# A message-passing layer on one core: first stage shared out differently, edge lists prepared in pieces, unread matmuls added

## The diff under test

- In groups 1 to 5 the second of the two copies of the transposes is done by VectorE. Three tiles' additions of `b_le` (two of group 11, the only one of group 12) go from GpSimd to VectorE.
- `sidx`, `dst_i` and `gt` are loaded for the first 14 units at first; the rest is loaded after the last stores. `slot` and `gt` are made in pieces: units 0 to 13 ahead of unit 0, the other 389 units in seven pieces of 56 units (224 columns), two steps each, one step per unit from unit 5.
- `aside` starts at unit 19 (was 4), and its count and flag move with it.
- TensorE does 8 matmuls of 512 columns, whose result nobody reads, after each of groups 8 to 12 and once after the first layer of unit 0.
- The two casts of raw values ahead of the loop come after group 12 (was 9) on ScalarE; the weight preparation on VectorE starts one step earlier.

```diff
-SPLIT = 9
+SPLIT = 12
-ASIDE = 4
-COUNT = 12
-OWN = 9
+ASIDE = 19
+COUNT = 27
+OWN = 8
+PART = 2 * GU
+PIECE = 8 * GU
+BEGIN = 5
+HALF = range(1, 6)
+THIRD = {11: (2, 3), 12: (0,)}
+WARM = 8
+PIECES = [(0, PART)] + [(u, min(u + PIECE, UNITS)) for u in range(PART, UNITS, PIECE)]
...
+            def more_indices(eng):
+                eng.wait_ge(s_z, 3)
+                for dst_ap, src_ap in others:
+                    eng.dma_start(dst_ap, src_ap).then_inc(s_j, 16)
...
+                for u0, u1 in PIECES:
+                    if u0 == PART:
+                        eng.wait_ge(s_j, 16 * len(others))
...
+                    link(eng, eng.tensor_copy(slot[:, lo:hi], dst_i[:, lo:hi]))
+                    last = eng.tensor_tensor(sv, bv, sv, ALU.subtract)
...
+                    last.then_inc(s_sl, 1)
+                    yield
+                    link(eng, eng.tensor_scalar(gt[:, lo:hi], gt[:, lo:hi], 0.0, 1.0, ALU.max, ALU.min))
+                    link(eng, eng.tensor_scalar(gt[:, lo:hi], gt[:, lo:hi], 0.01, None, ALU.add))
+                    yield
...
+                def half_copy(g):
+                    t, n = NODE_GROUPS[g]
+                    eng.wait_ge(s_t, g + 1)
+                    eng.tensor_copy(aggT[:, 1, t * P:(t + n) * P], bank[5 + 2 * (g % 2)][:, 0:n * P]).then_inc(s_ev, 1)
+
+                def some_rows(g):
+                    t, n = NODE_GROUPS[g]
+                    eng.wait_ge(s_bl, 16)
+                    eng.wait_ge(s_h, g + 1)
+                    for j in THIRD[g]:
+                        last = eng.tensor_tensor(x_sb[:, t + j, :], h[:, g % 2, j, :], ble[:, :], ALU.add)
+                    last.then_inc(s_hv, 1)
...
-                    for k in range(2):
+                    for k in range(1 if g in HALF else 2):
...
                     eng.wait_ge(s_o1, 16 * FIRST)
+                    a["more_indices"](eng)
...
+                        if u >= BEGIN:
+                            next(lists, None)
...
+                    def keep_busy(n):
+                        for _ in range(n):
+                            eng.matmul(LB[1][:, :], onr[:, :], onr[:, :].rearrange("p (a n) -> p a n", a=1)
+                                       .broadcast_to([P, 4, P]), start=True, stop=True)
+
+                    eng.wait_ge(a["s_m"], 6)
                     for g in b["tensor"](eng):
                         if g == FUSE:
                             a["fuse"](eng)
+                        if g > FUSE:
+                            keep_busy(WARM)
                     first_layer(0)
+                    keep_busy(WARM)
```

More of the change, by code:

```diff
@@ L110, in setup @@
             s_i = sem("s_i", c)
+            s_j = sem("s_j", c)
             s_m = sem("s_m", c)
@@ L129, in setup @@
             ]
+            C = 4 * PART
             edges = [
-                (dst_i[:, 0:FULL], dst_m), (dst_i[0:TAIL, FULL:TILES], dst[FULL * P:E][:, None]),
-                (sidx[:, 0:FULL], src_m), (sidx[0:TAIL, FULL:TILES], src[FULL * P:E][:, None]),
-                (gt[:, 0:FULL], pol_m), (gt[0:TAIL, FULL:TILES], pol[FULL * P:E][:, None]),
+                (sidx[:, 0:C], src_m[:, 0:C]), (dst_i[:, 0:C], dst_m[:, 0:C]), (gt[:, 0:C], pol_m[:, 0:C]),
                 (first_i[:, :], first[None, :].broadcast_to([P, GROUPS])),
+            ]
+            others = [
+                (dst_i[:, C:FULL], dst_m[:, C:FULL]), (dst_i[0:TAIL, FULL:TILES], dst[FULL * P:E][:, None]),
+                (gt[:, C:FULL], pol_m[:, C:FULL]), (gt[0:TAIL, FULL:TILES], pol[FULL * P:E][:, None]),
+                (sidx[:, C:FULL], src_m[:, C:FULL]), (sidx[0:TAIL, FULL:TILES], src[FULL * P:E][:, None]),
             ]
@@ L141, in indices @@
             def indices(eng):
-                eng.wait_ge(s_z, 3)
                 for dst_ap, src_ap in edges:
                     eng.dma_start(dst_ap, src_ap).then_inc(s_i, 16)
+            def more_indices(eng):
+                eng.wait_ge(s_z, 3)
+                for dst_ap, src_ap in others:
+                    eng.dma_start(dst_ap, src_ap).then_inc(s_j, 16)
             def gpsimd(eng):
@@ L212, in slots_and_gates @@
                 w = 4 * GU
-                m = FULL // w
-                sv = slot[:, 0:m * w].rearrange("p (g k) -> p g k", k=w)
-                bv = base[:, 0:m].rearrange("p (g k) -> p g k", k=1).broadcast_to([P, m, w])
                 eng.wait_ge(s_i, 16 * len(edges))
-                eng.tensor_copy(base[:, :], first_i[:, :])
-                link(eng, eng.tensor_copy(slot[:, :], dst_i[:, :]))
+                link(eng, eng.tensor_copy(base[:, :], first_i[:, :]))
                 link(eng, eng.tensor_scalar(base[:, :], base[:, :], float(TOP), None, ALU.min))
-                yield
                 eng.tensor_copy(base_i[:, :], base[0:1, :])
[L222 to L229, removed]
+                for u0, u1 in PIECES:
+                    if u0 == PART:
+                        eng.wait_ge(s_j, 16 * len(others))
+                    lo, mid, hi = 4 * u0, min(4 * u1, FULL // w * w), 4 * u1
+                    m = (mid - lo) // w
+                    sv = slot[:, lo:mid].rearrange("p (g k) -> p g k", k=w)
+                    bv = base[:, u0 // GU:u0 // GU + m].rearrange("p (g k) -> p g k", k=1).broadcast_to([P, m, w])
+                    link(eng, eng.tensor_copy(slot[:, lo:hi], dst_i[:, lo:hi]))
+                    last = eng.tensor_tensor(sv, bv, sv, ALU.subtract)
+                    if hi > mid:
+                        last = eng.tensor_scalar(slot[:, mid:hi], slot[:, mid:hi], -1.0,
+                                                 base[:, mid // w:mid // w + 1], ALU.mult, ALU.add)
+                    last.then_inc(s_sl, 1)
[3 more added lines that the diff above has]
+                    yield
             def aside(eng):
@@ L259, in flag @@
                 eng.tensor_copy(flag_i[:, :], bank[6][0:1, D:D + 1]).then_inc(s_fl, 1)
-            return {"weights": weights, "indices": indices, "gpsimd": gpsimd, "fuse": fuse, "count_bad": count_bad,
-                    "vector": vector, "edges": slots_and_gates, "aside": aside, "flag": flag, "s_i": s_i, "n_i": 16 * len(edges), "s_w": s_w,
+            return {"weights": weights, "indices": indices, "more_indices": more_indices, "gpsimd": gpsimd, "fuse": fuse, "count_bad": count_bad,
+                    "vector": vector, "edges": slots_and_gates, "aside": aside, "flag": flag, "s_i": s_i, "n_i": 16 * len(edges), "s_j": s_j, "n_j": 16 * len(others), "s_m": s_m, "s_w": s_w,
                     "n_w": 16 * len(loads)}
@@ L282, in nodes, with copied, added @@
             s_e = sem(f"s_e{tag}", c)
+            s_ev = sem(f"s_ev{tag}", c)
+            s_hv = sem(f"s_hv{tag}", c)
             s_id = sem(f"s_id{tag}", c)
+            def copied(eng, g):
+                eng.wait_ge(s_e, g + 1)
+                k = len([i for i in HALF if i <= g])
+                if k >= 1:
+                    eng.wait_ge(s_ev, k)
+            def added(eng, g):
+                eng.wait_ge(s_hb, sum(n - len(THIRD.get(i, ())) for i, (t, n) in enumerate(NODE_GROUPS) if i <= g))
+                k = len([i for i in THIRD if i <= g])
+                if k >= 1:
+                    eng.wait_ge(s_hv, k)
             def loads(eng):
@@ L295, in stores @@
                 for g, (t, n) in enumerate(NODE_GROUPS):
-                    eng.wait_ge(s_hb, g + 1)
+                    added(eng, g)
                     eng.dma_start(tables[t * P:(t + n) * P, :].rearrange("(t p) d -> p t d", p=P),
@@ L325, in vector @@
                         finish_group(s - 1)
+                    if s - 3 in HALF:
+                        half_copy(s - 3)
+                    if s - 3 in THIRD:
+                        some_rows(s - 3)
                     yield s
+                for g in range(G - 2, G):
+                    if g in THIRD:
+                        some_rows(g)
             def scalar(eng):
@@ L348, in scalar @@
                     if g >= 2:
-                        eng.wait_ge(s_hb, g - 1)
+                        added(eng, g - 2)
                         eng.wait_ge(s_t, g - 1)
@@ L372, in gpsimd @@
                     for j in range(n):
-                        last = eng.tensor_tensor(x_sb[:, t + j, :], h[:, g % 2, j, :], ble[:, :], ALU.add)
-                    last.then_inc(s_hb, 1)
+                        if j not in THIRD.get(g, ()):
+                            eng.tensor_tensor(x_sb[:, t + j, :], h[:, g % 2, j, :], ble[:, :], ALU.add).then_inc(s_hb, 1)
                     yield g
@@ L381, in tensor @@
                     if g >= 2:
-                        eng.wait_ge(s_e, g - 1)
+                        copied(eng, g - 2)
                     for j in range(n):
@@ L390, in nodes @@
             return {"loads": loads, "stores": stores, "vector": vector, "scalar": scalar, "gpsimd": gpsimd,
-                    "tensor": tensor, "h": h, "s_e": s_e, "s_hb": s_hb, "s_id": s_id}
```

(25 more changed lines are left out.)

## What the kernel has to compute

```python
h = maximum(layernorm(x), 0)                                   # per node, 256 features
e = relu(raw @ W_e1.T + b_e1) @ W_e2.T + b_e2                  # per edge
edge_emb = (e * (clip(polarity, 0, 1) + 0.01)) @ W_le.T + b_le
msg  = relu(h[src] + edge_emb)
aggr = segment_sum(msg, dst, 6250)
g = (h + aggr) @ W_g1.T + b_g1
out = x + relu(layernorm(g) * ln_g + ln_b) @ W_g2.T + b_g2
```

## Where the time went without the edit

| what | value |
|---|---|
| median of 3 runs | 2149.12 us (2147.61 to 2149.32) |
| profiled execution: time, span | 2149.62 us, 2147.9 us |
| PE, PEld busy | 98%, 92% |
| ACT, DVE, POOL busy | 98%, 95%, 75% |
| mean transfer rate | 163 GB/s |
| granted TensorE clock, 40 to 50, 50 to 60, 60 to 70 us | 0.78, 0.50, 0.87 |
| the same after 70 us, up to 2130 us | 1.00 |

### One profiled run, no edit

How to read it: one execution, slowest core, us unless ns; L and a number is a source line. 1 busy time by engine, 2 the same in 40 slices (tenths; PEclk the granted TensorE clock), 3 DMA queues, 4 the chain that set the end, 5 groups by cost and what they waited for, 6 DMA issues and landing times.

```text
span 2147.9 us, 48106 instructions
## 1 busy us (share of the span) xinstructions
PE 2099.8 (98%) x15528; PEld 1977.4 (92%) x15528; DVE 2046.4 (95%) x4094; ACT 2095.2 (98%) x4927; POOL 1615.2 (75%) x1679
## 2 busy tenths in 40 slices
PE   5899999999999999999999999999999999999997
PEld 4889999999999999999999999999999999999997
DVE  7999999999999999999999999999999999999996
ACT  7899999999999999999999999999999999999996
POOL 7777777777777777777777777777777777777774
PEclk9999999999999999999999999999999999999999
DMA  9655656665556666665666556665666556655652
GB/s 314 176 153 159 160 157 165 156 168 159 161 157 168 157 162 157 168 162 158 158 168 161 157 157 168 161 161 155 168 160 163 158 158 163 164 158 160 163 162 72
DMA packets 139635, 349.60 MB, mean 163 GB/s; under 512 B 35250, under 2 KB 61684, under 8 KB 139380
## 3 DMA queue, kind: packets, MB, share of 16 engines
q0 software_dynamic: 77376, 211.39, 35.3%
q1 hardware_dynamic: 62004, 135.08, 25.1%
HBM read 333.51 MB, written 12.82 MB: 161 GB/s over the span
## 4 chain that ended last, share of the span: by engine, by line
PE 88%; POOL 3%; DVE 3%; ACT 2%; issue 2%; DMA 1%; DVEq 0%; SPq 0%; ACTq 0%; POOLq 0%
PE bank L850 17%; PE bank L871 16%; PE bank L854 16%; PE bank L852 16%; PE bank L827 8%; PE bank L828 8%; PE bank L845 2%; PE bank L902 2%; PE bank L888 2%; POOL hx L583 2%; POOL x_sba L373 1%; DVE bank L705 1%; PE bank L895 1%; DVE hl L695 1%; DVE mhl L715 1%
## 5 line engine op out<-in xcount | busy, mean ns | idle before, releaser
L583 POOL DMA_INDIRECT hx<-gather_table,sidx x1612 | 1576.5, 978 | 493.9 <-issue 451.8
L850 PE MATMUL bank<-wcr,hh 128*128 128x256 f32 x3224 | 910.7, 282 | 3.1 <-ACT bank L599 0.8
L852 PE MATMUL bank<-wcr,hh 128*128 128x256 f32 x3224 | 900.9, 279 | 0.0
L854 PE MATMUL bank<-wcr,hl 128*128 128x256 f32 x3224 | 900.9, 279 | 0.0
L705 DVE SCALAR_TENSOR_TENSOR bank<-bank,gt,hx 128x256 f32<-128x256 f32 x1612 | 670.7, 480 | 5.4 <-DMA hx<-gather_table,sidx 4.8
L850 PEld LDWEIGHTS bank<-wcr,hh 128*128 128x128 f32 x3224 | 606.6, 188 | 41.9 <-issue 28.8
L852 PEld LDWEIGHTS bank<-wcr,hh 128*128 128x128 f32 x3224 | 606.5, 188 | 13.8
L854 PEld LDWEIGHTS bank<-wcr,hl 128*128 128x128 f32 x3224 | 606.6, 188 | 0.0
L715 DVE SCALAR_TENSOR_TENSOR mhl<-bank,mhl 128x512 fp32r<-128x512 f32 x806 | 519.3, 686 | 53.6 <-ACT mhl L606 41.2
L615 ACT ACTIVATE ha<-iota,slot 128x128 f32<-128x128 f32 x1612 | 546.3, 474 | 2.3 <-DVE slot L223 2.3
L695 DVE SCALAR_TENSOR_TENSOR hl<-bank,hh 128x512 fp32r<-128x512 f32 x806 | 514.9, 680 | 0.1
(11 more groups left out here) (100 smaller groups left out, 936.4 us busy)
## 6 DMA issues: line engine op xcount, KB each, us to landing
raw<-in_attrT SPq DMA_DIRECT2D x402, 256.0 KB
hx<-gather_table,sidx POOLq DMA_INDIRECT x1612
x_sba<-in_x SPq DMA_DIRECT2D x12, 512.0 KB, 8.8
gather_table<-x_sba SPq DMA_DIRECT2D x12, 512.0 KB, 7.6
xt<-in_x SPq DMA_DIRECT2D x48, 128.0 KB
out<-xt SPq DMA_DIRECT2D x48, 128.0 KB
dst_i<-in_dst_m SPq DMA_DIRECT2D x1, 805.5 KB
sidx<-in_src_m SPq DMA_DIRECT2D x1, 805.5 KB
```

What stands on the lines that cost most here:

```text
L583: eng.indirect_dma_start(out=hx[:, u % NX, j, :], out_offset=None, in_=tables, in_offset=bass.IndirectOffsetOnAxis(ap=sidx[:, t:t + 1], ax ...
L850: eng.matmul(o, hh[:, u % 2, k, e0:e0 + P], wcr[:, 0, k, :], start=False, stop=False, skip_group_check=seeded)
L852: eng.matmul(o, hh[:, u % 2, k, e0:e0 + P], wcr[:, 1, k, :], start=False, stop=False, skip_group_check=seeded)
L854: last = eng.matmul(o, hl[:, u % 2, k, e0:e0 + P], wcr[:, 0, k, :], start=False, stop=(j == 1 and k == 1), skip_group_check=seeded)
```

## Forecast, written ahead of the run

It took the road to the first gather (ScalarE's `h`, GpSimd's additions, last store, gathers) as the bound. 4 us gained and about 2.5 to 4 us given back were to make 2147 us, 8 times in 10 between 2142 and 2152.

## Timing with the edit

New time over old: 1.0024, so close to no change.

The changed kernel takes 2154.69 us (median of 16 runs, 2152.76 to 2159.01) against 2149.77 us for the kernel before (median of 16, 2147.61 to 2154.24). The ratio is 1.0024 with a 95% interval of 1.0016 to 1.0032: some 5 us slower. The profiled execution of the changed kernel took 2152.94 us, of which the profile covers 2151.1 us.

What follows compares the result with a forecast made beforehand.

Steps and rivals of the forecast that it cites:

- 4 us gained at the start: Before the loop: first gather 4.5 to 5.5 us earlier, about 1 us of it lost again, entered as 4 us gained.
- 2.5 to 4 us given back: Loop, units 5 to 18: added VectorE list work lengthens the units, entered in the sum as about 2.5 to 4 us.
- some 0.2 us of room in each unit: VectorE in the loop: extra work beyond some 0.2 us lengthens the unit, read from units of 4.91 and 5.62 us.
- 0.3 us net each: VectorE, units 5 to 18: 14 list steps lengthen their units by 0.3 us net each, 4 us.
- about 0.5 us: One list step on VectorE: two operations of 224 columns, 0.25 us plus overhead estimated, and a wait, about 0.5 us.
- 4.5 to 5.5 us earlier: Start of the first gather, at 56.13 us before: claimed to come 4.5 to 5.5 us earlier.
- the copies, the casts and the three tiles: Road to the first gather: copies at most about 1.5 us, casts about 1 us, tiles moved to VectorE 2 to 3 us.
- About 1 us of that: First gathers: about 1 us of the earlier start is lost because 2.4 MB of lists travel while they land.
- only to move, at the same price: The `aside` steps in the loop: claimed to change place only, at the same price.
- TensorE, whatever its clock: First units: unread matmuls keep the clock up, but PE (TensorE) is not what these units wait for; no size given.
- The strongest way to the other side: Each step costs its full 0.5 us, 7 us, and only 3 us of the start are kept: 2153 us.

## Afterwards

### Why the prediction was wrong

The changed kernel took 2154.69 us against 2149.77 us before. The main cause of the 5 us: the work on the lists moved from a place where VectorE had to wait (ahead of unit 0 it waited another 2.39 us for gathered rows in the kernel before, after preparing the whole lists) into units 5 to 18, where VectorE works all but without a break, and each of its 14 steps there costs its whole length. A unit takes 4.81 us of unbroken VectorE work without a list step and 5.43 us with one, for 0.61 us of step; 14 x 0.62 is 8.7 us. With the seven gate steps (the clip and the addition on `gt`) left out of the loop the kernel took 2149.8 us, 4.9 us less, level with the kernel before (ratio 1.000, 0.9990 to 1.0009).

The prediction forecast 2147 us, 4 us gained at the start and 2.5 to 4 us given back; the time came out above its range. From 2149.1 us these terms add up to 2147.6 to 2149.1 us, so 2147 lies below its own sum, and for the 2.5 us it gives no working. Point by point:

- VectorE was to have some 0.2 us of room in each unit, so that 14 steps would cost 0.3 us net each, 4 us in all. This is the step that failed, and the largest one: 14 x 0.62 us were paid, 8.7 us and not 4. No row showed the 0.2 us. The two units that it was read from, 4.91 us with 0.24 us of extra work and 5.62 us with 0.75, differ by 0.71 us, for 0.51 us more of work. A unit without any extra work takes 4.81 us when VectorE meets no wait, and then it has no gap. In a kernel with six gate steps put into units 28 to 38, which have node updates beside the edges, these still cost 0.57 us each (3.4 us in all, by its trace).
- A step was estimated at about 0.5 us. It was 0.61 us, that is 0.62 us of the unit. Cutting the lists into pieces also lengthened them: the four operations on the whole lists took 0.98, 1.80, 0.98 and 1.00 us, 4.8 us together, and seven pieces of 0.27, 0.39, 0.27 and 0.28 us take 8.5 us. From the two sizes, a column costs 0.51 ns in the one-operand operations and 1.03 ns in the subtraction, and each instruction about 0.16 us whatever its width. The Trainium skill, "VectorE: DVE Perf Modes", section "Mode 2×_2P — use both read ports for one tensor", says that an fp32 operation with a single tensor operand in SBUF can stream it through both read ports and so run at twice the rate of one with two tensors; the two slopes agree with that. "Perfetto Trace Analysis", section "Optimizing Scalar/DVE Operations", of the Trainium skill says that every VectorE operation carries a fixed overhead, some 60 ns on SBUF, so that larger operations can help where the engine is saturated. An overhead shows here too, but as 0.16 us of each instruction's time in the trace.
- The first gather was to start 4.5 to 5.5 us earlier, because the copies, the casts and the three tiles left the road to it. It started 4.18 us earlier, and the road did get shorter: GpSimd's additions ended at 47.68 us instead of 53.05. But the sum had no term for the transfers among which the last store travels. With all lists loaded early again and those shares kept, GpSimd finished 5.5 us earlier and the last store was issued at 48.1 us, but it took 6.9 us to land, GpSimd waited 8.32 us, and the first gather came at 55.91 us against 56.13 before: transfers without a break (the transfer engines' share is 1.05 from 48 to 56 us) then bound the end of the first stage. So the shorter road gave nothing until 2.4 MB of lists had left it as well. The late loads without the shares were not run; they could hardly have done it alone, since in the kernel before the last addition ended at 53.05 us and the last store, issued right after it, landed in 2.2 us. With lists and `aside` as before and only the shares, casts and unread matmuls of the change, the kernel took 2151.0 us (ratio 1.0002, 0.9992 to 1.0012).
- About 1 us of that was to be lost because the lists travel while the first gathers land. It was 1.7 us: 4.2 us ahead at the first gather, 2.5 at unit 2. The late loads are a gain all the same: with the lists loaded early and the pieces kept, the kernel took 2157.0 us against 2154.7.
- The `aside` steps, the check of the lists, were only to move, at the same price. In the changed kernel that holds: units 20 to 28 take 45.1 us, as units 5 to 13 did in the kernel before, where units 20 to 28 took 39.7. But it is not free to choose their place: with lists whole and `aside` late the kernel took 2152.6 us, and 2151.0 with `aside` back at unit 4. A VectorE with nothing extra to do reaches the gathers and waits (4.0 us in the trace), and that time is lost for the later work; the intervals of the two overlap (the spans are 1.1 us apart), so this term rests on the traces more than on the times.
- TensorE, whatever its clock, was not to be what the first units wait for. This held: without the unread matmuls the kernel took 2154.7 us, the same.
- The strongest way to the other side, each step at its full price with 3 us of the start kept, was put at 2153 us. This is the way it went, with a step of 0.62 us rather than 0.5 and 2.5 us kept at unit 2; the prediction gave being slower by over 0.2% a chance of 0.11.

The books close roughly: 8.7 us of list steps, less 2.5 us of lead at unit 2, is 6.2 us; the traces show 5.0 us behind at unit 28, and the rest lies about in waits: between 66 and 210 us VectorE waited 2.3 us in the kernel before (1.1 us of it once for a gather) and 0.9 us in the changed one. In the profiled runs 3.3 us of the 5.0 remain at the last unit, against 4.9 us by the medians; single executions differ by that much, and where in the late units it goes was not followed up. The two kernels with whole lists carry 3.3 and 3.6 us of time beyond their spans, all others 1.7 to 2.0 us; the cause stays open, and differences of their times from the others are that much less sure.

### What to carry to other kernels

Before work is moved off a prologue into a loop, find a stretch of the loop with no extra work in it and ask whether the engine that takes the work has a gap there: if it runs unbroken, as here, every microsecond comes back in full, and smaller pieces cost more than the whole (8.5 against 4.8 us). Work in a prologue that runs beside a wait for transfers can already be free, as the whole lists were. And before a compute engine's share of a prologue is shortened, see what the transfers do at its end; here the additions ended 5.5 us earlier and the first gather did not move until 2.4 MB were taken out of the transfers as well.

### What the runs showed of the hardware that was not expected

A gather of 128 rows of 1 KB landed 7.4 us after its issue (median over 46 to 66 us) while SyncE's queue kept the transfer engines busy for 85% of the time from the first gather on, against 2.9 us as the median over the whole changed kernel. TensorE's granted clock, 1.00 through 50 to 60 us with TensorE at work all the time, averaged 0.61 of full speed from 66 to 70 us after 3.79 us without work, so it stood at the lower of its two levels (1.2 and 2.4 GHz) for most of that stretch; it was back at 1.00 from 70 to 80 us.
